# Six small bias products of each layer moved from the variance's bank to the spread's

## The diff under test

The six products are now issued at the head of the spread of a layer's first tile, ahead of its wait for the root, into columns 128 to 133 of the spread's bank, beside the 128 columns that the spread itself fills. The two additions are issued behind the scaling of that tile. The bank's next user waits for both readers, the scaling and the additions. Everything else stays in its order.

```diff
+        BIAS_AT = TILE * 1
...
             def variance(e):
                 done(pe, fsq_done, e)
                 bank = take_bank(pe, e.bank.var, (eps_done, e.n + 2))
-                if e.first:
-                    pe.wait_ge(ld_ffn[e.L % 2], (e.L // 2 + 1) * 64)
+                nc.tensor.matmul(bank[:, 0:1], fxsq[:, :], mean_w[:, 0:1], start=True, stop=True,
+                                 skip_group_check=True).then_inc(var_done, 1)
+
+            def spread(f):
+                bank = take_bank(pe, f.bank.spread, (xn_done, f.n + 2), *[(bias_done, f.L + 2)] * f.first)
+                if f.first:
+                    pe.wait_ge(ld_ffn[f.L % 2], (f.L // 2 + 1) * 64)
                     for g in range(2):
                         for k, (off, n) in enumerate(HCH):
-                            nc.tensor.matmul(bank[0:n, 1 + 3 * g + k:2 + 3 * g + k],
-                                             w1[:, e.L % 2, g * HIDDEN + off:g * HIDDEN + off + n],
-                                             vec[:, e.L % 2, 1:2], start=True, stop=True, skip_group_check=True)
-                nc.tensor.matmul(bank[:, 0:1], fxsq[:, :], mean_w[:, 0:1], start=True, stop=True,
-                                 skip_group_check=True).then_inc(var_done, 1)
-
-            def spread(f):
+                            nc.tensor.matmul(bank[0:n, BIAS_AT + 3 * g + k:BIAS_AT + 1 + 3 * g + k],
+                                             w1[:, f.L % 2, g * HIDDEN + off:g * HIDDEN + off + n],
+                                             vec[:, f.L % 2, 1:2], start=True, stop=True, skip_group_check=True)
                 done(pe, ln_root_done, f)
-                bank = take_bank(pe, f.bank.spread, (xn_done, f.n + 2))
                 nc.tensor.transpose(bank[:, 0:TILE], ln_inv[:, 0:1].broadcast_to([P, P]), identf[:, :])\
                     .then_inc(spread_done, 1)
...
 (variance_eps, VectorE)
-                if e.first:
-                    dve.wait_ge(ld_ffn[e.L % 2], (e.L // 2 + 1) * 64)
-                    for n, ks in ((P, slice(0, 2)), (HCH[2][1], slice(2, 3))):
-                        last = nc.vector.tensor_tensor(
...
-                    last.then_inc(bias_done, 1)
                 nc.vector.tensor_scalar(ln_var[:, :], var[:, 0:1], EPS, None, ALU.add)\
                     .then_inc(eps_done, 1)
...
 (over_deviation, VectorE)
                     .then_inc(xn_done, 1)
+                if f.first:
+                    dve.wait_ge(ld_ffn[f.L % 2], (f.L // 2 + 1) * 64)
+                    for n, ks in ((P, slice(0, 2)), (HCH[2][1], slice(2, 3))):
+                        last = nc.vector.tensor_tensor(
...
+                    last.then_inc(bias_done, 1)
```

More of the change, by code:

```diff
@@ L434, in variance @@
                 bank = take_bank(pe, e.bank.var, (eps_done, e.n + 2))
-                if e.first:
-                    pe.wait_ge(ld_ffn[e.L % 2], (e.L // 2 + 1) * 64)
-                    for g in range(2):
-                        for k, (off, n) in enumerate(HCH):
-                            nc.tensor.matmul(bank[0:n, 1 + 3 * g + k:2 + 3 * g + k],
-                                             w1[:, e.L % 2, g * HIDDEN + off:g * HIDDEN + off + n],
-                                             vec[:, e.L % 2, 1:2], start=True, stop=True, skip_group_check=True)
                 nc.tensor.matmul(bank[:, 0:1], fxsq[:, :], mean_w[:, 0:1], start=True, stop=True,
@@ L445, in spread @@
             def spread(f):
+                bank = take_bank(pe, f.bank.spread, (xn_done, f.n + 2), *[(bias_done, f.L + 2)] * f.first)
+                if f.first:
+                    pe.wait_ge(ld_ffn[f.L % 2], (f.L // 2 + 1) * 64)
+                    for g in range(2):
+                        for k, (off, n) in enumerate(HCH):
+                            nc.tensor.matmul(bank[0:n, BIAS_AT + 3 * g + k:BIAS_AT + 1 + 3 * g + k],
+                                             w1[:, f.L % 2, g * HIDDEN + off:g * HIDDEN + off + n],
+                                             vec[:, f.L % 2, 1:2], start=True, stop=True, skip_group_check=True)
                 done(pe, ln_root_done, f)
-                bank = take_bank(pe, f.bank.spread, (xn_done, f.n + 2))
                 nc.tensor.transpose(bank[:, 0:TILE], ln_inv[:, 0:1].broadcast_to([P, P]), identf[:, :])\
@@ L990, in variance_eps @@
                 var = banks[e.bank.var]
-                if e.first:
-                    dve.wait_ge(ld_ffn[e.L % 2], (e.L // 2 + 1) * 64)
-                    for n, ks in ((P, slice(0, 2)), (HCH[2][1], slice(2, 3))):
-                        last = nc.vector.tensor_tensor(
-                            bias[0:n, e.L % 2, :].rearrange("p (g k) -> p g k", k=3)[:, :, ks],
-                            var[0:n, 1:7].rearrange("p (g k) -> p g k", k=3)[:, :, ks],
-                            vec[0:n, e.L % 2, 3:9].rearrange("p (g k) -> p g k", k=3)[:, :, ks], ALU.add)
-                    last.then_inc(bias_done, 1)
                 nc.vector.tensor_scalar(ln_var[:, :], var[:, 0:1], EPS, None, ALU.add)\
@@ L1010, in over_deviation @@
                     .then_inc(xn_done, 1)
+                if f.first:
+                    dve.wait_ge(ld_ffn[f.L % 2], (f.L // 2 + 1) * 64)
+                    for n, ks in ((P, slice(0, 2)), (HCH[2][1], slice(2, 3))):
+                        last = nc.vector.tensor_tensor(
+                            bias[0:n, f.L % 2, :].rearrange("p (g k) -> p g k", k=3)[:, :, ks],
+                            banks[f.bank.spread][0:n, BIAS_AT:BIAS_AT + 6].rearrange("p (g k) -> p g k", k=3)[:, :, ks],
+                            vec[0:n, f.L % 2, 3:9].rearrange("p (g k) -> p g k", k=3)[:, :, ks], ALU.add)
+                    last.then_inc(bias_done, 1)
             def hidden(f):
```

## The computation

```python
def ffn_layer(x, g, bln, W1, b1, W2, b2):
    mu = x.mean(-1, keepdims=True)
    var = ((x - mu) ** 2).mean(-1, keepdims=True)
    xn = (x - mu) / jnp.sqrt(var + 1e-05) * g + bln
    hg = xn @ W1 + b1
    a, gate = jnp.split(hg, 2, -1)
    return a * jax.nn.gelu(gate, approximate=False) @ W2 + b2
...
for i in range(DEPTH):
    x = attn_layer(shift_tokens(x), Wqkv[i], q_scale[i], k_scale[i], Wo[i]) + x
    x = ffn_layer(shift_tokens(x), ln_g[i], ln_b[i], W1[i], b1[i], W2[i], b2[i]) + x
return x
...
x = x + 0.5 * _L0_ffn_ref(_layernorm(x, axis=-1), ...)
x = x + _L0_attn_ref(_layernorm(x, axis=-1), ...)
x = x + 0.5 * _L0_ffn_ref(_layernorm(x, axis=-1), ...)
```

## Baseline

| what | before |
| --- | --- |
| time, median of 3 runs | 2075.59 us (2075.14 to 2077.22) |
| profiled execution, its own time | 2074.47 us |
| its span, slowest core (0) | 2072.7 us |
| spans of the 8 cores | 2061.8 to 2072.7 us |
| mean granted TensorE clock of the cores | 0.981 to 0.985 |
| TensorE matmuls busy | 1969.4 us, 95% |
| VectorE / GpSimd / ScalarE busy | 85% / 84% / 81% |
| bias products, L439 | 15.5 us in 144 records |
| bias additions, L994 | 2.7 us in 24 |

### Profiler output for the unedited kernel

The page is one execution under the profiler, slowest core; times in us unless marked ns, Lnnn a source line. Parts: engine busy times, 40 slices in busy tenths (PEclk is TensorE's granted clock), DMA queues, the critical chain, the costliest instruction groups (busy, mean ns, idle before and its releaser), DMA issues. The chain is left out here.

```text
span 2072.7 us, 88356 instructions; the slowest of 8 cores (2061.8 to 2072.7 us)
## 1 busy us (share of the span) xinstructions
PE 1969.4 (95%) x32727; PEld 1687.9 (81%) x32727; DVE 1771.3 (85%) x4304; ACT 1674.3 (81%) x3218; POOL 1735.5 (84%) x2196
## 2 busy tenths in 40 slices
PE   5999999999999999999999999999999789897887
PEld 3788888888888888888888888888886567776776
DVE  4999899998999999999999999999973679777884
ACT  3798888898889989889988988898984368776774
POOL 5899888998889989899889998899970489877873
PEclk8999999999999999999999999999998999999998
DMA  6111212112121121211212112211210021121110
GB/s 170 38 43 48 74 41 61 51 41 74 47 63 43 42 81 38 64 51 42 74 47 63 43 42 81 59 43 51 69 42 23 1 61 40 54 83 60 48 50 25
DMA packets 70220, 112.52 MB, mean 54 GB/s; under 512 B 10043, under 2 KB 39619, under 8 KB 68390
## 3 DMA queue, kind: packets, MB, share of 16 engines
q1 hardware_dynamic: 69798, 106.87, 18.1%
HBM read 46.93 MB, written 0.13 MB: 23 GB/s over the span
## 5 line engine op out<-in xcount | busy, mean ns | idle before, releaser
L1252 POOL TENSOR_TENSOR qk<-raw,scratch 128x512 f32<-128x512 f32 x468 | 599.6, 1282 | 55.1 <-PE bank L349 39.1
L1291 POOL TENSOR_TENSOR qk<-qk,inv 128x512 f32<-128x512 f32 x468 | 479.3, 1046 | 0.2 <-POOL inv L1279 0.2
L638 ACT ACTIVATE scratch<-bank 128x512 f32<-128x512 f32 x468 | 268.0, 595 | 164.5 <-PE bank L339 144.9
L337 PE MATMUL bank<-w_hi,x_hi 128*128 128x512 f32 x702 | 333.2, 475 | 18.9 <-issue 7.6
L938 DVE TENSOR_TENSOR scratch<-bank,tab 128x256 f32<-128x256 f32 x936 | 345.7, 411 | 3.6 <-POOL tab L1238 1.0
L947 DVE TENSOR_REDUCE sums<-scratch 128x8 f32<-128x512 f32 x468 | 317.3, 680 | 12.4 <-ACT scratch L638 8.9
L928 DVE TENSOR_TENSOR raw<-bank,tab 128x512 f32<-128x512 f32 x468 | 318.5, 683 | 0.4 <-ACT scratch L638 0.3
L1297 POOL TENSOR_TENSOR scratch<-scratch,rinv 128x512 f32<-128x512 f32 x234 | 243.1, 1043 | 74.2 <-DVE rinv L970 45.7
L627 ACT ACT_TABLE_LOAD x230 | 295.1, 1283 | 6.6 <-issue 2.5
L349 PE MATMUL bank<-identf,qk 128*128 128x128 f32 x1872 | 285.6, 278 | 14.1 <-POOL qk L1291 6.8
L696 ACT ACTIVATE pT<-bank 64x512 f32<-64x512 f32 x468 | 276.4, 591 | 9.2 <-PE bank L349 3.9
(11 more groups left out here) (157 smaller groups left out, 3676.6 us busy)
## 6 DMA issues: line engine op xcount, KB each, us to landing
v_area<-v_area SPq DMA_DIRECT2D x234, 192.0 KB, 3.2
wraw<-w_qkv_dram SPq DMA_DIRECT2D x11, 1536.0 KB, 8.0
v_area<-v_area SPq DMA_DIRECT2D x105, 128.0 KB, 2.3
trig_sb<-trig_dram SPq DMA_DIRECT2D x96, 128.0 KB, 3.1
wo<-w_o_dram SPq DMA_DIRECT2D x12, 512.0 KB, 4.6
w<-w_dram SPq DMA_DIRECT2D x12, 341.0 KB
w<-w_dram SPq DMA_DIRECT2D x12, 128.0 KB
xm<-x_t_dram SPq DMA_DIRECT2D x4, 256.0 KB, 7.5
```

The lines of the kernel that those rows point to most:

```text
L337: nc.tensor.matmul(out[:, :], hi, w_part(w_hi, a.L, k), start=True, stop=False)
L1252: nc.gpsimd.tensor_tensor(qk[:, i, :], cosp[:, i, :], sinp[:, i, :], ALU.add).then_inc(rope_done[i], 1)
L1291: nc.gpsimd.tensor_tensor(heads(qk[:, i, :]), heads(qk[:, i, :]), per_head(rnorm[:, i, :]), ALU.mult).then_inc(norm_done[i], 1)
```

## Expected

The prediction took TensorE's own order to bound the first block, worth nothing there; in the second block 1.8 us gained less 0.7 us lost, about 1 us, gave 2074.5 us, with a range of 2068.5 to 2078.5.

## Timing with the edit

About level: a run takes 0.21% more time than it did.

| what | before | changed |
| --- | --- | --- |
| time, median of 12 runs | 2076.02 us | 2080.97 us |
| ratio of the times, 95% interval | | 1.0021 [1.0013, 1.0029] |
| span of the slowest core, profiled execution | 2072.7 us | 2078.0 us |
| mean span of the 8 cores (worked out) | 2067.3 us | 2073.2 us |
| mean granted clock of the 8 cores (worked out) | 0.9838 | 0.9808 |

The changed kernel is slower by 0.21%. The forecast, 2074.5 us with 2068.5 to 2078.5, missed it. Ratios here are over executions that the chip's slower state left alone, so some medians, which hold every execution, do not follow them.

The account below looks back on a forecast made before the run.

Parts of the forecast that it names:

- The first block is worth nothing: First block: the six first tiles gain nothing each, since TensorE's own order bounds it and no work is removed.
- In the second block the products fill the wait that stands ahead of the spread: Second block, first tiles: products fill TensorE's 0.30 us wait for the root, at most 1.8 us gained over six layers.
- In three layers the gate's products use the spread's bank and wait for VectorE's additions: Second block, three layers: the gate's products also wait for the additions, about 0.22 us each, 0.7 us lost.
- The next long stop hangs on a DMA that the change doesn't start sooner, so the lead is lost there: Second block: VectorE's lead is lost at the 3.03 us stop for a transfer of v, in such layers.
- the 1.1 us of net gain: Second block: 1.8 us from the filled wait less 0.7 us for the bank, called about 1 us gained.
- The named way to slower: Second block: earlier transfers and buffers meet others badly, one stop added in two layers, 6 us: 2081 us; slower 0.12.

## Afterwards

### Why the prediction was wrong

**The main cause.** The second block's first three layers each have a stop of TensorE ahead of its products of attention weights with v, and the stop ends when a transfer of v lands. That transfer is queued behind a 1.5 MB load of weights. With the change TensorE came 0.53 to 0.60 us sooner to the stop, and v landed 0.7 to 1.2 us later: the stops grew from 3.45, 2.90 and 2.90 us to 4.82, 4.67 and 4.37 us. In the second layer v was late because a 16 KB fetch of TensorE's own instructions, 1.1 us long, was served, by the order of the packets, ahead of the last few of v (on 8 of 8 cores, before on none; in the third layer on 7 against none). With the fetches moved along TensorE's order by 82 added small matmuls, and nothing of the change undone, v landed at 8.24 us in the second layer instead of 9.26 us, and the stop was 3.40 us instead of 4.67 us. The time fell from 2080.97 to 2073.09 us, but only 2.0 us of that are stops for v; 3.2 us are other stops of TensorE, which both kernels had. With the change in the second block alone the kernel took 2079.82 us, so that is where it costs. With the load issued behind v the three stops are gone in both kernels, and the mean spans over the cores are 1.5 us apart instead of 4.1 us. The times of these two runs, 0.9932 [0.9912, 0.9951] and 0.9916 [0.9899, 0.9932] of the kernel before, do not exclude that some of the loss lies elsewhere.

**How the sum comes out.** Mean span of the profiled executions, +5.9 us: first block -0.2; later landing of v in the three layers 0.68, 1.16 and 0.88, together 2.7 us; the remaining 3.4 us is not measured as one thing. The granted clock fits it: 0.9838 to 0.9808 over the span is 12.6 us more at half clock (twice the fall times the span), which costs at most half of that, 6.3 us. In the kernel before, where a core ran the second layer at full clock it took 73.2 us, and with one fall to half clock 74.8 us. That this makes up the rest is argued, not shown by a run of its own. In the first of the three layers the whole 0.68 us is a late start of the load on 3 cores of 8 after and 1 of 8 before (v at 11.2 to 11.4 us). Two kernels that kept the old order and only got 4 or 12 extra matmuls had it on 3 or 4 of 8 cores, with v at 9.27 and 9.23 us in the mean against 9.28 us with the change, so it need not be the change's. What is left for the change is 2.0 us in the second and third layers.

Point by point:

- **The first block is worth nothing: right.** Six layers end within 0.2 us of before in the mean. TensorE is the bound there and its order holds the same work. The last tile of each of the first five layers is done 1.2 us sooner than the tiles around it, since VectorE no longer stands in front of its additions, and the next first tile gives it back.
- **In the second block the products fill the wait that stands ahead of the spread (TensorE's product that lays the root over a bank), at most 1.8 us over six layers: right in direction, and only as an earlier arrival.** TensorE reached the stop 0.53 to 0.60 us sooner in each of the three layers, 1.7 us together, where 0.30 us a layer had been counted. None of it reached the end, and the last two layers, 58.2 and 58.7 us in both kernels, gained nothing.
- **In three layers the gate's products use the spread's bank and wait for VectorE's additions, 0.7 us lost: wrong.** They started 0.6 us sooner, in step with everything ahead of them (second layer, core 5); the bank cost nothing that shows there.
- **"The next long stop hangs on a DMA that the change doesn't start sooner, so the lead is lost there": the step that failed.** It is right that the transfer was issued at the same moment, 0.43 us behind the load in both kernels. I took the same issue for the same landing. It landed 1.16 us later in the second layer, because between issue and landing other transfers are served too, and one of them, a fetch of TensorE's own instructions, now went ahead of its last packets. Why it went ahead stays open: 4 or 12 small matmuls added to the kernel before, to move its fetches the same way, left v's landing at 8.14 and 8.01 us (1.001 [0.9997, 1.0023] and 0.9991 [0.9972, 1.0009] of its time). The term should have been not zero but a loss: 2.0 us in two layers (2.7 us in three, with the load's late start), plus what the lower clock behind a longer stop takes, and the 1.1 us of net gain should not have been counted.
- **The named way to slower**, transfers that meet others at worse moments, one stop more in two layers, 2081 us, is the kind of thing that happened. That its time is the measured one is luck: no stop was added, and three grew by 1.4, 1.8 and 1.5 us. I gave slower a chance of 0.12. Nothing in the rows weighed against it: the stop was ended by a DMA with a 1.5 MB load in front, and nothing said which way a shift of half a microsecond would go there. The range should have reached above 2081 us.

### What to carry to other kernels

A stop that ends with a DMA has a landing time, not just an issue time: look at what else is in flight between the two, and that includes the engines' instruction fetches, which a change of order can move. Where a small transfer that TensorE waits for is queued behind a large load that nobody waits for soon, turn them round first (here worth 0.84%, four times what the change lost), and judge small reorderings only after that.

### What was unexpected of the hardware

- Instruction fetch can be on the path: one 16 KB packet took 1.1 us on a DMA engine and held back a few of 192 packets that TensorE waited for. Adding 82 small matmuls in an idle stretch made the changed kernel 8 us faster, through nothing that they compute.
- TensorE stood still for 0.6 to 2.1 us in the middle of runs of equal matmuls, with nothing to wait for, and in all 40 cases of the first two layers a 16 KB fetch had ended 1.2 to 1.6 us before it went on. The same 82 matmuls took these stops from 3.5 to 0.2 us per core.
- A longer stop came with a lower clock behind it: after 2.73 us of standing still it stayed at 1.00, after 5.45 us it was 0.50 for the next 3.09 us, and the same 64 products took 3.68 us instead of 2.08 us. Of the 24 stops before, 7 left the clock at 1.00 for the next 3 us; of the 24 after (3.15 to 6.71 us long), none.
